# A message-passing layer: 126,000 of the edges taken out of the indirect gathers, their rows picked by one-hot products

**Profile.** One profiled execution on the slowest core, in us unless ns is written; L12 is line 12 of the kernel. 1 busy time (PEld: TensorE's weight loads), 2 busy tenths in 40 slices (PEclk: granted clock), 3 DMA queues, 4 the chain that ended last, 5 costly groups with the idle time before them and its releaser, 6 DMA issues.

```text
span 4136.6 us, 66765 instructions
## 1 busy us (share of the span) xinstructions
PE 2568.9 (62%) x18445; PEld 2355.6 (57%) x18445; DVE 1392.1 (34%) x5248; ACT 1299.2 (31%) x2719; POOL 3064.0 (74%) x3261
## 2 busy tenths in 40 slices
PE   6876665665665665666656655756656666566565
PEld 5765555555555555555555555755555555565554
DVE  3633333333333333333333333533333333343333
ACT  4532322322222222223223223522222232342232
POOL 3777777777777777777777777777777777777775
PEclk8655555555555555555555555555555555555555
DMA  7522222222222222222222223422222222232222
GB/s 209 167 81 75 75 76 76 75 76 75 75 76 76 76 76 75 76 76 75 76 76 75 76 76 89 134 76 75 76 75 76 76 75 76 82 105 76 76 75 62
DMA packets 299636, 345.96 MB, mean 84 GB/s; under 512 B 80148, under 2 KB 246290, under 8 KB 299595
## 3 DMA queue, kind: packets, MB, share of 16 engines
q0 software_dynamic: 103168, 211.49, 19.2%
q1 hardware_dynamic: 195044, 129.06, 10.8%
q10 hardware_dynamic: 1383, 4.95, 0.3%
HBM read 321.68 MB, written 23.50 MB: 83 GB/s over the span
## 4 chain that ended last, share of the span: by engine, by line
POOL 72%; issue 24%; PE 1%; POOLq 1%; DMA 1%; DVE 0%; ACT 0%; SPq 0%; ACTq 0%; DVEq 0%
POOL rows L511 72%; DMA rows<-in_x_dram 1%; PE pre_ps L1013 0%; PE win_ps L1080 0%; POOLq L507 0%; POOLq L46 0%; PE xT_ps L1005 0%; POOLq L509 0%; POOLq L36 0%; ACT rows L575 0%; PE win_ps L1031 0%; ACT arrays L681 0%; PE pre_ps L1069 0%; SPq L399 0%; PE win_ps L1090 0%
## 5 line engine op out<-in xcount | busy, mean ns | idle before, releaser
L511 POOL DMA_INDIRECT rows<-A_tab,src_now x3224 | 3048.4, 946 | 986.3 <-issue 981.9
L1080 PE MATMUL win_ps<-arrays 128*128 128x64 f32 x6448 | 1469.0, 422 | 1456.9 <-DVE arrays L771 1434.8
L1080 PEld LDWEIGHTS win_ps<-arrays 128*128 128x128 f32 x6448 | 1406.9, 330 | 1516.7 <-DVE arrays L771 1494.6
L782 DVE SCALAR_TENSOR_TENSOR arrays<-rows,meta_now,pre_ps 128x128 f32<-128x128 f32 x3224 | 868.3, 341 | 2534.4 <-DMA rows<-A_tab,src_now 2507.8
L646 ACT ACTIVATE arrays<-arrays 128x1024 f32<-128x1024 f32 x403 | 425.3, 1055 | 1714.3 <-DVE arrays L782 1714.3
L1069 PE MATMUL pre_ps<-b_part,spread 64*128 64x128 bf16 x9672 | 589.5, 309 | 18.0 <-ACT spread L629 15.7
L1069 PEld LDWEIGHTS pre_ps<-b_part,spread 64*128 64x128 bf16 x9672 | 483.1, 141 | 66.4 <-ACT spread L629 16.5
L636 ACT COPY win_sum<-win_ps 128x64 f32<-128x64 f32 x403 | 85.7, 213 | 926.9 <-PE win_ps L1080 926.9
L624 ACT ACTIVATE apart<-at_row,spread_no 128x512 bf16<-128x512 bf16 x403 | 284.4, 706 | 16.1 <-DMA at_row<-at_tab 15.9
L771 DVE TENSOR_TENSOR arrays<-xT_ps,meta_now 128x512 f32<-128x512 f32 x403 | 278.5, 691 | 13.7
L629 ACT ACTIVATE spread<-apart 128x512 bf16<-128x512 bf16 x403 | 253.6, 629 | 83.0 <-ACT apart L624 80.6
(11 more groups left out here) (75 smaller groups left out, 480.9 us busy)
## 6 DMA issues: line engine op xcount, KB each, us to landing
rows<-A_tab,src_now POOLq DMA_INDIRECT x3224
at_row<-at_tab SPq DMA_DIRECT2D x806, 64.0 KB
b_part<-B_tab SPq DMA_DIRECT2D x806, 48.0 KB
B_tab<-arrays SPq DMA_DIRECT2D x24, 384.0 KB, 2.8
rows<-in_x_dram SPq DMA_DIRECT2D x24, 256.0 KB, 3.2
A_tab<-rows SPq DMA_DIRECT2D x24, 256.0 KB, 3.0
arrays<-in_x_dram SPq DMA_DIRECT2D x24, 256.0 KB, 3.9
out_dram<-arrays SPq DMA_DIRECT2D x24, 256.0 KB, 2.6
```

The lines of the kernel that those rows point to most:

```text
L511: nc.gpsimd.indirect_dma_start(out=rows[:, slot, t, :], out_offset=None, in_=A_tab, in_offset=bass.IndirectOffsetOnAxis(ap=src_now[:, slot ...
L782: last = nc.vector.scalar_tensor_tensor(out=hid[:, slot % 2, t, :], in0=rows[:, slot, t, :], scalar=meta_now[:, slot % RING, 1, t:t + 1], ...
L1080: last = nc.tensor.matmul(win_ps[:, slot, 0:WINDOW], hid[:, slot, t, :], onehot[:, ring_slot, t, :], start=(t == 0), stop=(t == TILES - 1))
```

**Starting point.**

| what | value |
|---|---|
| time, median of 3 runs | 4137.15 us (4136.72 to 4139.1) |
| the profiled execution | 4138.33 us, its span 4136.6 us |
| PE (TensorE matmul) busy | 2568.9 us (62%) |
| DVE (VectorE) busy | 1392.1 us (34%) |
| ACT (ScalarE) busy | 1299.2 us (31%) |
| POOL (GpSimd) busy | 3064.0 us (74%) |
| the chain that ended last | POOL's gathers (line 511) 72%, issue 24% |
| moved by DMA | 345.96 MB, mean 84 GB/s |

**Task.**

```python
x_i = x[row] * edge_attr[:, None]          # row = src, edge_attr = edge_weight
x_j = x[col]                               # col = dst
combined = jnp.concatenate([x_i, x_j], axis=1)
h = jax.nn.relu(combined @ W1 + b1)
messages = h @ W2 + b2
out = out.at[col].add(messages)            # out starts at zero
x = _layernorm(x + out, axis=-1)
```

**Change tried.** With E = 412,500 the sizes come to 35 bodies of 8 blocks: 280 blocks of 1024 edges are still gathered, and 33 lists of 3840 edges (126,720 places) are not. In body k the 8 blocks go on as before, list k is sorted, and list k-1 is consumed:

- sorting: each edge gets a kind, `src >> 8` (a group of 256 nodes, 49 of them; loops in kind 49), and a rank within the kind, counted by products of the one-hot kinds with triangular matrices. A product per 128 edges then puts five words (place in the group, destination, weight in three bf16 parts) into one of 50 x 128 slots. The two first words go through HBM and come back as rows spread over all partitions.
- consuming: the whole source table, now kept in HBM as three bf16 parts as well, is streamed through SBUF in 13 packs of 8 chunks of 128 nodes. For each kind, TensorE picks the 128 A rows with 6 one-hot products (2 chunks x 3 parts) and the B rows with 3, ScalarE weighs, VectorE adds, ScalarE applies the relu, and a float32 one-hot product adds them up over the list's 128 destinations.
- around it: block indices, weights and positions are loaded from HBM per block, no longer copied out of SBUF by VectorE; `pre_ps` and the window's sums have one buffer in PSUM where they had two; the bf16 parts of A are made in body 0; the 25 node quads all run after the last body.

The core of the diff:

```diff
+LIST_TILES = 30
+LIST = LIST_TILES * P
+GROUP_CHUNKS = 2
+SLICE = 4
+WORDS = 5
+PREP_STEPS = 20
+SPARE = 10240
...
+    BODIES = 4
+    while BODIES * TILES * BLOCK + (BODIES - 2) * LIST < E:
+        BODIES += 1
+    STD = BODIES * TILES
+    LISTS = BODIES - 2
+    PACKS = -(-KINDS // 4)
+    LAST_PACK = KINDS - 4 * (PACKS - 1)
+    SLOTS = PACKS * 4 * P
...
+        def pack_steps(i):
+
+
+
+            at = [0, 0, 2, 4, 6, 8, 10, 13, 16]
+            return range(at[i] - 2, at[i + 1] - 2)
+
+        def main_stretch(eng, body):
+
+
+
+            for k in range(3):
+                body(k, counts=True, consumes=k > 0, finishes=k > 1)
+            with eng.Fori(3, LISTS, 1) as k:
+                body(k, counts=True, consumes=True, finishes=True)
+            body(LISTS, counts=False, consumes=True, finishes=True)
+            body(LISTS + 1, counts=False, consumes=False, finishes=True)
...
+            def load_src(s, slot):
+
+                sp.wait_ge(landed[slot], rounds(s, slot, ROWS_RING, DMA * TILES))
+                sp.dma_start(src_now[:, slot, :], col_src[:, bass.ds(s * TILES, TILES)]).then_inc(src_loaded[slot], DMA)
+
+            def load_meta(s, slot):
+                hold(sp, z_ready, s - RING + 1)
+                sp.dma_start(meta_now[:, slot, :, :], col_meta[:, :, bass.ds(s * TILES, TILES)]
+                             .rearrange("a p t -> p a t")).then_inc(block_loaded[slot], DMA)
...
+            def load_pack(k, q, near):
+
+                hold(sp, a_gathered, k * PACKS - PACKS + q - 2 if q >= 3 else k * PACKS - PACKS)
+                if q < PACKS - 1:
+                    sp.dma_start(a_pack[:, q % 3, :, :, :].rearrange("p c k d -> p c (k d)"),
+                                 A3_rows[:, 8 * q:8 * q + 8, :]).then_inc(pack_loaded[q % 3], DMA)
+                else:
+                    sp.dma_start(a_pack[:, q % 3, 0:2, :, :].rearrange("p c k d -> p c (k d)"),
+                                 A3_rows[:, 8 * q:8 * q + 2, :]).then_inc(pack_loaded[q % 3], DMA)
+                    sp.dma_start(a_pack[:, q % 3, 2:4, :, :].rearrange("p c k d -> p c (k d)"),
+                                 A3_tab[bass.ds(near, 2 * P), :].rearrange("(c p) k -> p c k", p=P)
+                                 ).then_inc(pack_loaded[q % 3], DMA)
...
 
             def gather(s, slot):
 
-                pool.wait_ge(idx_staged, s + 1)
+                if isinstance(s, int) and s < ROWS_RING:
+                    pool.wait_ge(first_staged, 1)
+                else:
...
+            def spread_slots(k, q):
+
+                act.wait_ge(row_loaded[q % 4], (packs_before(k, q, 4) + 1) * DMA)
+                hold(act, b_spread_ready, k * PACKS - PACKS + q)
+                n = pack_kinds(q) * P
+                nc.scalar.activation(b_apart[:, 0:n], slot_row[:, q % 4, 1, 0:n], ACT.Square,
+                                     bias=lane[:, 2:3]).then_inc(b_apart_ready, 1)
+                act.wait_ge(b_apart_ready, k * PACKS - PACKS + q + 1)
+                hold(act, b_gathered, k * PACKS - PACKS + q - 1 if q >= 2 else k * PACKS - PACKS)
+                hold(act, list_counted, k - 1)
+                nc.scalar.activation(b_spread[:, q % 2, 0:n], b_apart[:, 0:n], ACT.Relu, bias=1.0, scale=-1.0,
+                                     accum_out=list_count[:, q:q + 1]).then_inc(b_spread_ready, 1)
+
+            def weigh(k, q):
+
+                act.wait_ge(a_gathered, k * PACKS - PACKS + q + 1)
+                act.wait_ge(slots_read, k)
+                hold(act, list_scattered, k * PACKS - PACKS + q - 2 if q >= 3 else k * PACKS - PACKS)
+                for j in range(pack_kinds(q)):
+                    last = nc.scalar.activation(slot_hid[:, q % 3, j, :], a_ps[:, j, :], ACT.Copy,
+                                                scale=slot_w[:, 4 * q + j:4 * q + j + 1])
+                last.then_inc(weighed, 1)
+
+            def hidden_slots(k, q):
+
+                act.wait_ge(slot_z, k * PACKS - PACKS + q + 1)
+                here = slot_hid[:, q % 3, 0:pack_kinds(q), :]
+                nc.scalar.activation(here, here, ACT.Relu).then_inc(slot_hidden, 1)
...
+            def find_digits(k, i):
+
+                n = slice_tiles(i)
+                hold(dve, before_ready, k * SLICES + i - 1)
+                hold(dve, loaded, k * SLICES + i - 1)
+                nc.vector.tensor_tensor(digits[:, i % 2, 0:n, :], kind_ps.unsqueeze(1).broadcast_to((P, n, KINDS)),
+                                        l_kind[:, i * SLICE:i * SLICE + n].unsqueeze(2).broadcast_to((P, n, KINDS)),
+                                        ALU.is_equal).then_inc(digits_ready, 1)
+
+            def find_places(k, i):
+
+                n = slice_tiles(i)
+                dve.wait_ge(before_ready, k * SLICES + i + 1)
+                hold(dve, placing, (k * SLICES + i) * 2)
+                nc.vector.tensor_tensor(ranks[:, 0:n, :], digits[:, i % 2, 0:n, :], before_ps[:, 0:n, :],
+                                        ALU.mult).then_inc(ranked, 1)
+                hold(dve, loaded, k * SLICES + i - 1)
+                nc.vector.tensor_tensor(load[:, i % 2, 0:n, :, :],
+                                        digits[:, i % 2, 0:n, :].unsqueeze(3).broadcast_to((P, n, KINDS, WORDS)),
+                                        word_ps[:, i * SLICE:i * SLICE + n, :].unsqueeze(2)
+                                        .broadcast_to((P, n, KINDS, WORDS)), ALU.mult).then_inc(load_ready, 1)
+                dve.wait_ge(ranked, k * SLICES + i + 1)
+                nc.vector.tensor_reduce(place[:, 0:n], ranks[:, 0:n, :], AX.X, ALU.add).then_inc(placing, 1)
+                dve.wait_ge(placing, (k * SLICES + i) * 2 + 1)
+                nc.vector.tensor_tensor(place_hot[:, i % 2, 0:n, :], rank_ps.unsqueeze(1).broadcast_to((P, n, P)),
+                                        place[:, 0:n].unsqueeze(2).broadcast_to((P, n, P)),
+                                        ALU.is_equal).then_inc(placing, 1)
...
+            def spread_kinds(k, q):
+
+                n = pack_kinds(q) * P
+                dve.wait_ge(row_loaded[q % 4], (packs_before(k, q, 4) + 1) * DMA)
+                hold(dve, a_gathered, k * PACKS - PACKS + q - 1 if q >= 2 else k * PACKS - PACKS)
+                for c in range(GROUP_CHUNKS):
+                    last = nc.vector.tensor_scalar(a_spread[:, q % 2, c, 0:n], slot_row[:, q % 4, 0, 0:n],
+                                                   lane[:, c:c + 1], None, ALU.is_equal)
+                last.then_inc(a_spread_ready, 1)
+
+            def hot_slots(k, q):
+
+                n = pack_kinds(q)
+                hold(dve, list_scattered, k * PACKS - PACKS + q - 1 if q >= 2 else k * PACKS - PACKS)
+                nc.vector.tensor_tensor(slot_hot[:, q % 2, 0:n, :], rank_ps.unsqueeze(1).broadcast_to((P, n, P)),
+                                        slot_meta[:, 1, 4 * q:4 * q + n].unsqueeze(2).broadcast_to((P, n, P)),
+                                        ALU.is_equal).then_inc(hot_ready, 1)
+
+            def add_slots(k, q):
+
+                n = pack_kinds(q)
+                dve.wait_ge(weighed, k * PACKS - PACKS + q + 1)
+                dve.wait_ge(b_gathered, k * PACKS - PACKS + q + 1)
+                nc.vector.tensor_tensor(slot_hid[:, q % 3, 0:n, :], slot_hid[:, q % 3, 0:n, :], b_ps[:, 0:n, :],
+                                        ALU.add).then_inc(slot_z, 1)
...
+                        prepare_list(k)
+                    if counts:
+                        find_digits(k, i)
+                    if not beyond(s + 2, STD):
+                        one_hots(s + 2, (i + 2) % RING)
+                    pre_hidden(s, i)
+                    if not (isinstance(s, int) and s == 0):
+                        add_sums(s - 1)
+                    if finishes and i == 0:
+                        at = dve.value_load(list_row[0:1, 0, bass.ds(k - 2, 1)], min_val=0, max_val=NP - P)
+                        dve.wait_ge(list_turned, k - 1)
+                        dve.wait_ge(sum_added, s)
...
+                        nc.vector.tensor_tensor(to, to, b_ps[:, 0, :], ALU.add).then_inc(list_added, 1)
+                        dve.wait_ge(list_added, k - 1)
+                    if counts:
+                        find_places(k, i)
+                    if isinstance(k, int) and k == 0:
+                        for q in range(i * QUADS // TILES, (i + 1) * QUADS // TILES):
+                            rest_again(q, q % 2)
+                            low_again(q, q % 2)
+                    if consumes:
+                        for j in pack_steps(i):
+                            if j + 2 < PACKS:
+                                spread_kinds(k, j + 2)
+                            if 0 <= j < PACKS:
+                                hot_slots(k, j)
+                                add_slots(k, j)
...
             def spread_window(s, slot):
 
                 pe.wait_ge(spread_ready, s + 1)
```

(215 more changed lines are left out.)

857 lines of the change are left out of this document (556 added, 301 removed).

**Outcome.** The kernel needs nearly the same time, 0.3% less.

The changed kernel takes 4126.24 us (median of 11 runs, 4114.39 to 4132.84) against 4137.15 us: a ratio of 0.997, interval 0.996 to 0.998. It is faster by a quarter of a per cent, where ten per cent were forecast. The profiled execution after has a span of 4115.3 us.

What follows compares the result with a forecast made beforehand. Three resources of 75 to 80 us each, chained in order, were to bound a body at 102 us, not the gathers. 33 lists 3370, first and last body 210, setup 75, settling and nodes 70: 3720 us, range 3200 to 4350.

Steps and rivals of the forecast that it cites:

- the gathers set the pace: Blocks of the kernel before: GpSimd issues 81 gathers in 100 us, VectorE's adds wait for rows; 9.9 us a block.
- 123 blocks fewer take some 1220 us off: Block loop: the change drops 123 of 403 blocks, about 1220 us of gathers.
- the lists would then stretch a body beyond the gathers' 80 us: Bodies of eight blocks and a list: 102 us expected, no longer bound by the gathers' 80 us.
- the mechanism named for it: Bodies with a list: three resources of 75 to 80 us each, chained in order with single-buffered PSUM.
- The loads of the engines: Per body: VectorE 75 us, ScalarE about 65, TensorE about 160 at 1.2 GHz and 80 at 2.4.
- The forecast for TensorE: List products in a body: four float32 products take 1.71 us near full clock; fifty are 21 us there, 43 at half.
- On VectorE a list was put at 50 us: List work on VectorE: some 60 operations at 0.69 us for 512 float32 elements, about 50 us.
- the term for how these loads chain up: Body with a list: resources of 75 to 80 us each, chained in order, give 102 us a body.
- what was put at 355 us around them: Outside the 33 lists: first and last body 210 us, setup 75, settling and nodes 70, no longer overlapped.
- The way to the other side: TensorE waits so often in every block that its clock partly falls back: 125 us a body, 4480 us; slower 0.29.

**Why the forecast had the direction right and the size wrong.**

3720 us were forecast, and 4126.24 measured: 11 us gained instead of 417. That the direction held is luck: a third of a microsecond more in each of the 33 bodies would have eaten the 11 us.

That the gathers set the pace, and that 123 blocks fewer take some 1220 us off, held in the main: with all list work left out the kernel took 3023 us, 1114 less than before.

That the lists would then stretch a body beyond the gathers' 80 us, so that these fall off the path, held too: with seven of eight gathers left out the changed kernel still took 4126.64 us. So did the mechanism named for it, engines that wait for one another in order.

The loads of the engines were about right. Forecast for a body were 75 us of VectorE, 65 of ScalarE and 80 of TensorE at full clock; the trace has 70, 59, and 85 at a granted clock of 0.85 of 2.4 GHz. Part of this agreement is luck. The forecast for TensorE took four float32 products at 1.71 us for a time near full clock; the granted clock was 0.50 in that stretch of the setup (27.4 to 29.1 us), and at the full one four take 1.11 us. A list's fifty are then 14 us and not 21, and TensorE's sum for a body 73 us at full clock, not 80; the lower clock of the body hid the difference. On VectorE a list was put at 50 us, from some 60 operations of 0.69 us, which make 41; the trace has 47, which is 70 less the 23 that eight blocks take at the 289 us in 1000 of the kernel without lists.

The step that failed is the term for how these loads chain up: "102 us a body", about 22 us above the fullest engine. A body took 112.3 us. With 33 of them that is 340 of the 395 us by which the profiled span of 4115 us exceeds the forecast. Some 54 us more are in what was put at 355 us around them (setup, first and last body, settling and nodes): it took 286 us until the second body began, in which the bf16 parts of A are made between the first blocks, and 123 us after the last consumed list, 409 in all.

The main cause of the outcome, that a change with 1114 us to win gained 11, is the consuming of the lists: sorting alone beside the gathers took 3028.5 us, 5 more than no list work, and consuming them as well 4126. Within it, the order of ScalarE's queue is the largest single cost that was found. In each pack step ScalarE first spreads one-hots two packs ahead, into a buffer that TensorE is still reading, and only then weighs the rows that TensorE has picked. Those rows have one bank in PSUM, so TensorE can't pick the next ones before; and VectorE, which adds to the weighed rows, comes late to the block's adds, behind which the next weighing stands in turn. TensorE waited 696 us for the weighing, VectorE 440. With the weighing put first, and not an instruction more or less, TensorE waited 197 us, VectorE 28, and the kernel took 3620.5 us, 506 less; with a third buffer for these one-hots in place of the other order, 433 and 51 us, and 3879.66 us. With the weighing first a body takes 97.4 us: the 22 us of the forecast were enough for the rest of the chain, and this order of a queue is what they lacked. The forecast had named engines "chained through one another in order with single-buffered PSUM", but priced the chain by a guess and did not follow one pack through the queues. The weighing behind a wait for TensorE's next products can be read in the diff: on ScalarE the spreading holds for the B products of the pack that it then weighs.

The way to the other side, that TensorE's clock falls back in such waits, took place in part: the same 24 products took 1.50 us after 0.19 us of idle time, at a granted clock of 1.00, and 2.72 us after 4.13 us, at 0.50; over a body it was 0.85. The Trainium skill's page "TensorE: Matmul & The Clock Gate" (section "HAM oscillation — how this bites in real kernels") says that idle gaps between bursts of matmuls bring the clock down again; those two numbers agree. But it did not fall in every such wait: after 3.44 us the products took 2.72 us at 2015.39, and after 3.43 us they took 1.50 us here:

```profile
2047.00 1.50 PE L1669 MATMUL bank<-spare,arrays 128*128 128x128 bf16 x24 [3.43 <-ACT spare L989]
```

The miss of 10 us a body does not need the clock: with the weighing first it was 0.87 from 1000 to 3000 us, against 0.85 there in the changed kernel, and a body took 97.4 us. What a full clock throughout would have given, no run shows.

The Trainium skill's page "Perfetto Trace Analysis" (section "Optimization Strategy") has one look for the gaps on the engine that should be full and for what ends them, and says of bubbles that come back the same that there may be too few buffers. The runs agree by half: one buffer more in SBUF took 247 us off, the mere order of a queue 506.

What stays open: even with the weighing first a body is 17.5 us above the gathers' 79.9, some 580 us in 33 bodies, of which 6 us a body are still this wait; the remaining gaps were not taken apart by a run. Nor was a second bank for the A rows tried, or the third buffer together with the other order.

**What to carry to other kernels.**

When work is moved from a saturated engine to four others that stand half idle, a sum of busy times that fits is not enough: follow one unit of the work through every in-order queue, and price the loop by what stands ahead of each release. In a queue, put first what another engine waits for, and behind it what prepares the future; an instruction that may itself wait must not stand before a release. Parts of a large change can be priced apart in a few runs (no list work 3023 us, sorting alone 3029, all 4126), and that tells at once which part to look into.

**What the runs showed of the hardware.**

- An indirect gather of 128 rows cost GpSimd the same 0.946 us, with VectorE 62% busy in place of 31 and the DMA engines at 0.63 in place of 0.27.
- Taking 7 of 8 gathers out of the loop (142 GB/s in place of 173) did not change the time, 4126.64 against 4126.24 us: at a DMA share of 0.63 the gathers' traffic did not hold the bodies up.
- In the bodies that consume lists TensorE was 76% busy and the granted clock 0.85; with sorting alone it was 76% busy too, and the clock 0.51.
